# Routing most of the last mixture of experts during the attention ahead of it

## What was changed

The first 28 tiles (14 batches) are now routed within the attention. After the second maxima split of a batch, GpSimd computes layer norm and gate scores of the batch before it, with elementwise products and halving sums (`score`). In the last batch VectorE picks the experts and computes the places (`choose`, `places`), with one TensorE job between, and GpSimd issues 28 scatters. Full slots come first in the sorted buffer, then one partial slot for each expert, then further ones; the slots are 40 instead of 39, and 21 of them are full and known without the last tiles. The weights of the mixture are read in the last batch. The sorted rows hold x, its mean and its reciprocal deviation (132 words, before 260), and VectorE normalizes each slot in the loop (`rows_of`). The last 4 tiles are normalized, scored and placed by VectorE and TensorE between slots 1 and 9 (five pieces of VectorE work), and GpSimd scatters them ahead of the store of slot 10.

```diff
@@ -27,8 +27,10 @@
 E = 8
 CAP = B * S // E
 HID = 4 * D
-SLOTS = T + E - 1
-ROW = 2 * D + 4
+SLOTS = T + E
+ROW = D + 4
+TE = T - 2 * QT
+SURE = TE - E + 1
...
+                        if not follow and g == 1 and kt == 0:
+                            do.choose()
+                        if not follow and g == 1 and kt == 7:
+                            job(do.places, b, par)
...
+            def halve(t, n):
+
+                while n > 1:
+                    n //= 2
+                    st.link(g_.tensor_tensor(t[:, :, 0:n], t[:, :, 0:n], t[:, :, n:2 * n], ALU.add))
+
+            def score(b):
+
+                pool.wait_ge(x_final, b + 1)
+                pool.sem_inc(pool_passed, 1)
+                at = slice(QT * b, QT * b + QT)
+                x, mean, rstd = X[:, at, :], k.XR[:, at, D], k.XR[:, at, D + 1]
+                st.link(g_.tensor_tensor(sq[:, :, 0:D // 2], x[:, :, 0:D // 2], x[:, :, D // 2:D], ALU.add))
+                halve(sq[:, :, :], D // 2)
+                st.link(g_.tensor_scalar(mean, sq[:, :, 0], 1.0 / D, 0.0, ALU.mult, ALU.add))
+                st.link(g_.tensor_tensor(cen[:, :, :], x, over(mean, D), ALU.subtract))
+                st.link(g_.tensor_tensor(sq[:, :, :], cen[:, :, :], cen[:, :, :], ALU.mult))
+                halve(sq[:, :, :], D)
+                st.link(g_.tensor_scalar(spread[:, :], sq[:, :, 0], 1.0 / D, EPS, ALU.mult, ALU.add))
+                st.link(g_.tensor_tensor(rstd, spread[:, :], k.mhalf[:, 0:QT], ALU.pow))
+                st.link(g_.tensor_tensor(cen[:, :, :], cen[:, :, :], over(rstd, D), ALU.mult))
+                for q in range(QT):
+                    st.add(g_.tensor_tensor(prod[:, q, :, :], rows(cen[:, q, :], E),
+                                            wgb[:, :].rearrange("p (d e) -> p e d", e=E), ALU.mult))
+                st.after()
+                each = prod[:, :, :, :].rearrange("p q e d -> p (q e) d")
+                halve(each, D)
+                st.link(g_.tensor_tensor(lg[:, at, :], prod[:, :, :, 0], rows(k.bg[:, :], QT), ALU.add))
+                st.restart()
+                pool.sem_inc(lg_ready, 1)
...
+            split_bias()
+            pool.wait_ge(wgb_in, 16 * 2)
             for b in range(1, B - 1):
                 spread_values(b + 1, (b + 1) % 2)
                 split_maxima(2 * b + 1)
                 if b + 3 < B:
                     split_keys(b + 3)
                 split_maxima(2 * b + 2)
+                score(b - 1)
             split_maxima(2 * B - 1)
             pool.wait_ge(k.keys_out, 48 * (B - 2))
+            pool.wait_ge(halves, 16 * 4)
+            pool.wait_ge(pos_ready, 1)
+            for j in range(TE):
+                g_.indirect_dma_start(out=k.sorted[:, :], out_offset=bass.IndirectOffsetOnAxis(posi[:, j:j + 1], 0),
+                                      in_=k.XR[:, j, :], in_offset=None).then_inc(k.sorted_in, 16)
...
+            sp.wait_ge(pv_done, KT * HG * (B - 1))
+            sp.wait_ge(k.keys_out, 48 * (B - 2))
+            for dst, src in ((k.w1[:, :, :], a["L1_ffn_W1"].rearrange("e d h -> d e h")),
+                             (k.w2[:, :, :, :].rearrange("p e c d -> p (e c) d"),
+                              a["L1_ffn_W2"].rearrange("e (c p) d -> p (e c) d", p=P)),
+                             (k.b1T[:, :, :], a["L1_ffn_b1"].rearrange("e (c p) -> p e c", p=P)),
+                             (k.wg[:, :], a["L1_ffn_Wg"])):
+                sp.dma_start(dst, src).then_inc(e_in, 16)
             sp.wait_ge(guard_in, 64 * B)
+            sp.wait_ge(e_in, 16 * 4)
...
+            def places(job, buf):
+                pe.wait_ge(e_consts, 1)
+                pe.wait_ge(cum_ready, 1)
+                work(job)
+                total = cum[0] if (TE - 1).bit_length() % 2 else cum[1]
+                t.matmul(buf[:, 0:E], k.all1[:, :], total[:, TE - 1, :], start=True, stop=True)
+                o = buf[:, WIN:WIN + TE * E]
+                t.matmul(o, k.before[:, :], ohb[:, :, :].rearrange("p j e -> p (j e)"), start=True, stop=False)
+                t.matmul(o[:, E:TE * E], k.all1[:, :], total[:, 0:TE - 1, :].rearrange("p j e -> p (j e)"),
+                         start=False, stop=True).then_inc(work_ready, 1)
...
+            def choose():
+
+                dve.wait_ge(lg_ready, TE // QT)
+                dve.wait_ge(e_consts, 1)
+                chosen(v, st, lg, mx, k.rank, ohb, TE)
+                running(v, st, ohb, cum, TE)
+                dve.sem_inc(cum_ready, 1)
+
+            def places(job, buf):
+
+                dve.wait_ge(work_ready, job + 1)
+                cnt, loc = buf[:, 0:E], buf[:, WIN:WIN + TE * E].rearrange("p (j e) -> p j e", e=E)
+                st.link(v.tensor_tensor(more[:, :, :], over(cnt, TE), rows(steps[:, :], E), ALU.is_ge))
+                st.link(v.tensor_reduce(whole[:, :], more[:, :, :], AX.X, ALU.add))
+                st.link(v.tensor_tensor(upto[:, :, :], rows(whole[:, :], E), k.tri[:, :, :], ALU.mult))
+                st.link(v.tensor_reduce(ends[:, :], upto[:, :, :], AX.X, ALU.add))
+                st.link(v.tensor_tensor(base_[:, :], ends[:, :], whole[:, :], ALU.subtract))
+                st.link(v.tensor_scalar(base_[:, :], base_[:, :], float(P), None, ALU.mult))
+                st.link(v.tensor_scalar(whole[:, :], whole[:, :], float(P), None, ALU.mult))
+                st.link(v.tensor_tensor(k.rest[:, :], cnt, whole[:, :], ALU.subtract))
+                st.link(v.tensor_copy(k.full[:, :], ends[:, E - 1:E]))
+                st.link(v.tensor_scalar(k.partial[:, :], k.number[:, :], k.full[:, 0:1], float(P), ALU.add, ALU.mult))
+                st.link(v.tensor_tensor(shift[:, :], k.partial[:, :], whole[:, :], ALU.subtract))
+                st.link(v.tensor_tensor(shift[:, :], shift[:, :], base_[:, :], ALU.subtract))
+                st.link(v.tensor_tensor(tmp[:, :, :], loc, rows(whole[:, :], TE), ALU.is_ge))
+                st.link(v.tensor_tensor(tmp[:, :, :], tmp[:, :, :], rows(shift[:, :], TE), ALU.mult))
+                st.link(v.tensor_tensor(tmp[:, :, :], loc, tmp[:, :, :], ALU.add))
+                dve.sem_inc(work_read, 1)
+                st.link(v.tensor_tensor(tmp[:, :, :], tmp[:, :, :], rows(base_[:, :], TE), ALU.add))
+                st.link(v.tensor_tensor(tmp[:, :, :], tmp[:, :, :], ohb[:, :, :], ALU.mult))
+                st.link(v.tensor_reduce(pos[:, :], tmp[:, :, :], AX.X, ALU.add))
+                st.link(v.tensor_copy(posi[:, :], pos[:, :]))
+                dve.sem_inc(pos_ready, 1)
...
+def chosen(v, st, lg, mx, rank, ohb, n):
+
+    st.link(v.tensor_reduce(mx[:, :], lg[:, :, :], AX.X, ALU.max))
+    st.link(v.tensor_tensor(lg[:, :, :], lg[:, :, :], over(mx[:, :], E), ALU.is_equal))
+    st.link(v.tensor_tensor(lg[:, :, :], lg[:, :, :], rows(rank[:, :], n), ALU.mult))
+    st.link(v.tensor_reduce(mx[:, :], lg[:, :, :], AX.X, ALU.max))
+    st.link(v.tensor_tensor(ohb[:, :, :], lg[:, :, :], over(mx[:, :], E), ALU.is_equal))
+
+
+def running(v, st, ohb, cum, tiles):
+
+    src, n = ohb, 1
+    while n < tiles:
+        dst = cum[0] if src is not cum[0] else cum[1]
+        st.add(v.tensor_copy(dst[:, 0:n, :], src[:, 0:n, :]))
+        st.link(v.tensor_tensor(dst[:, n:tiles, :], src[:, n:tiles, :], src[:, 0:tiles - n, :], ALU.add))
+        src, n = dst, 2 * n
...
+            sp.wait_ge(k.sorted_in, 16 * TE)
             for s in range(SLOTS):
+                if s == SURE:
+                    sp.wait_ge(k.sorted_in, 16 * T)
...
+            pool.wait_ge(var_ready, 1)
+            st.link(g_.tensor_tensor(XR[:, TE:T, D + 1], var[:, :], k.mhalf[:, 0:LT], ALU.pow))
+            pool.sem_inc(rstd_ready, 1)
             out = k.out.rearrange("b s d -> (b s) d")
             for s in range(SLOTS):
+                if s == LATE:
+                    pool.wait_ge(pos_ready, 1)
+                    for j in range(LT):
+                        g_.indirect_dma_start(out=k.sorted[:, :], out_offset=bass.IndirectOffsetOnAxis(posi[:, j:j + 1], 0),
+                                              in_=XR[:, TE + j, :], in_offset=None).then_inc(k.sorted_in, 16)
...
+            def rows_of(s):
+
+                dve.wait_ge(x_in[s % XB], nth(s, XB))
+                if s >= XN:
+                    dve.wait_ge(xt_ready, s - XN + 1)
+                x = xs[s % XB]
+                v.tensor_scalar(xn[s % XN][:, :], x[:, 0:D], x[:, D:D + 1], x[:, D + 1:D + 2], ALU.subtract, ALU.mult
+                                ).then_inc(xn_ready, 1)
...
+            slab(0)
+            slab(1)
+            late_sums()
+            for s in range(XN - 1):
+                rows_of(s)
+            late_rows()
+            late = {2: late_turned, 4: late_choice, 6: late_counts, 7: late_places, 9: late_who}
             for s in range(SLOTS):
+                if s + XN - 1 < SLOTS:
+                    rows_of(s + XN - 1)
                 if s + 2 < SLOTS:
                     slab(s + 2)
                 finish(s)
```

(160 more changed lines are left out.)

217 lines of the change are left out of this document (59 added, 158 removed).

## The program it belongs to

```python
# x: (16, 256, 128); context: (16, 1601, 96)
x = x + tanh(g_xattn[1]) * attention(layernorm(x), context)   # 16 heads
h = layernorm(x)
gate_scores = h @ Wg + bg                      # 8 experts
top1 = argmax(gate_scores, axis=-1)
hid = relu(h @ W1[top1] + b1[top1])            # 128 -> 512
y = hid @ W2[top1] + b2[top1]                  # 512 -> 128
out = x + tanh(g_ffn[1]) * y
```

## Baseline

| what | value |
|---|---|
| median of 3 runs | 2861.34 us (2854.84 to 2862.76) |
| profiled execution | 2868.78 us, its span 2866.8 us |
| TensorE, VectorE, ScalarE, GpSimd busy over the span | 2391.9, 2180.8, 2107.9, 1280.6 us |
| TensorE, ScalarE, GpSimd busy in 2000 to 2400 us (attention) | 385.3, 364.8, 124.8 us |
| VectorE busy in 2000 to 2400, 2600 to 2640, 2640 to 2680 us | 384.2, 28.0, 6.6 us |
| first mixture work of VectorE | at 2675.10 us |
| 32 scatters into the sorted buffer, issued by GpSimd (L2378) | from 2722.55 to 2761.68 us |
| first and last layer-one product of the 39 slots (L2526) | at 2768.18 and 2853.27 us |
| granted TensorE clock in 2670 to 2680, 2680 to 2760, 2800 to 2867 us | 0.73, 0.50, 0.94 |
| weights of the experts read by two transfers of 2048 KB | landing 9.2 us after issue (median) |

### Its profile

One profiled execution on the slowest core, in us unless ns is written; L12 is line 12 of the kernel. 1 busy time (PEld: TensorE's weight loads), 2 busy tenths in 40 slices (PEclk: granted clock), 3 DMA queues, 4 the chain that ended last, 5 costly groups with the idle time before them and its releaser, 6 DMA issues. The chain is left out here.

```text
span 2866.8 us, 61230 instructions
## 1 busy us (share of the span) xinstructions
PE 2391.9 (83%) x19829; PEld 1254.5 (44%) x19829; DVE 2180.8 (76%) x7977; ACT 2107.9 (74%) x3547; POOL 1280.6 (45%) x1753
## 2 busy tenths in 40 slices
PE   7958888888888888766878689999999999999538
PEld 5735555555555555544622123333333333333337
DVE  8828887788887888715745699999999999996413
ACT  5749888888989898823412159989999998999325
POOL 1427777777777777722300152232332222200154
PEclk9988988999889988888978779999999999999669
DMA  8820000000000000054251123434444434330222
GB/s 242 263 95 3 22 14 14 16 14 14 14 13 14 17 21 14 7 193 144 41 138 35 46 79 105 97 99 97 108 106 104 105 99 100 94 61 3 60 97 67
DMA packets 163685, 205.77 MB, mean 72 GB/s; under 512 B 78812, under 2 KB 131330, under 8 KB 163350
## 3 DMA queue, kind: packets, MB, share of 16 engines
q1 hardware_dynamic: 152998, 161.80, 22.2%
q0 software_dynamic: 10352, 39.92, 4.0%
HBM read 135.19 MB, written 66.60 MB: 70 GB/s over the span
## 5 line engine op out<-in xcount | busy, mean ns | idle before, releaser
L2170 ACT ACTIVATE pb<-sps 128x512 f32<-128x512 f32 (+1 forms) x1664 | 897.8, 597 | 137.3 <-PE sps L2112 120.6
L2195 DVE TENSOR_REDUCE mx<-wps 128x2 f32<-128x1024 f32 x768 | 886.1, 1219 | 33.1 <-PE wps L2082 24.4
L1076 DVE MAX8 cand<-sc 128x8 f32<-128x46 f32 (+1 forms) x4480 | 602.9, 199 | 137.5 <-issue 77.9
L2127 PE MATMUL ops<-pb,va 128*9 128x256 f32 x6656 | 515.8, 382 | 9.5 <-issue 2.6
L852 PE MATMUL scores<-ctxT,qT 97*128 97x512 f32 (+1 forms) x1024 | 437.2, 576 | 80.5 <-ACT sc L964 69.5
L852 PEld LDWEIGHTS scores<-ctxT,qT 97*128 97x128 f32 x1024 | 206.8, 212 | 318.2 <-issue 218.4
L735 POOL TENSOR_TENSOR prf<-sc,prf 128x1601 f32<-128x1601 f32 x64 | 229.8, 3590 | 126.9 <-ACT prf L971 126.9
L827 PE MATMUL misc<-diag,prs 128*128 128x128 f32 (+1 forms) x1664 | 237.9, 300 | 7.0 <-issue 6.1
L735 POOL TENSOR_TENSOR prs<-sc,prs 128x1601 f32<-128x1601 f32 x64 | 230.6, 3604 | 16.8 <-ACT prs L971 13.8
L827 PEld LDWEIGHTS misc<-diag,prs 128*128 128x128 f32 (+1 forms) x1664 | 217.2, 207 | 17.3 <-issue 13.9
L2127 PEld LDWEIGHTS ops<-pb,va 128*9 128x9 f32 x6656 | 99.6, 89 | 253.3 <-ACT pb L2170 180.4
(11 more groups left out here) (407 smaller groups left out, 4071.0 us busy)
## 6 DMA issues: line engine op xcount, KB each, us to landing
FO<-keys SPq DMA_DIRECT2D x392, 50.0 KB
XX<-keys SPq DMA_DIRECT2D x392, 50.0 KB
ctxn<-in_ctx_dram SPq DMA_DIRECT2D x32, 576.0 KB
keys<-kpb POOLq DMA_DIRECT2D x42, 400.2 KB, 3.5
toep<-kernpad SPq DMA_DIRECT2D x8, 2048.0 KB, 14.9
values<-s_vs SPq DMA_DIRECT2D x16, 832.0 KB, 6.0
XX<-values SPq DMA_DIRECT2D x16, 832.0 KB, 4.5
keysf<-s_kf SPq DMA_DIRECT2D x16, 800.5 KB
```

The costliest lines, as they stand in the source:

```text
L1076: st.add(v.max(cand[s % 2][:, 8 + n:8 + n + 7 * NP + 1:NP], sc[s % 4][:, c:c + w]))
L2127: ins = t.matmul(ops[VW * i:VW * i + DH1 + 1, 0:S], va[par][0:kn(kt), kt, 4 * g + i, :], pb[(UNITS * g + 2 * kt + i % 2) % 8][0:kn(kt), i ...
L2170: nc.scalar.activation(pb[(UNITS * g + u) % 8][0:rows_, :, :], sps[(UNITS * g + u) % SB][0:rows_, :, :], ACT.Exp).then_inc(p_ready, 1)
L2195: v.tensor_reduce(mx4[:, m // 2, :, 2 * g + m % 2, c], both, AX.X, ALU.max).then_inc(work_read, 1)
```

## Measured

Run time went down by 2.3%.

The changed kernel takes 2798.22 us (median of 4 runs, 2790.94 to 2803.36) against 2862.05 us for the kernel before (median of 4 runs, 2854.84 to 2873.24): ratio 0.9771, with a 95% interval from 0.9742 to 0.9800. The gain is 64 us where 73 were forecast.

What follows compares the result with a forecast made beforehand. The scatter was taken as the new floor, with the first transpose 80 us earlier and 7 us given back: 2861 - 80 + 7 = 2788 us, between 2776 and 2812.

Steps and rivals of the forecast that it cites:

- TensorE nearly unused: Serial stretch from the start of the mixture to the first slot's transpose: 92.1 us with TensorE hardly working, nearly all movable.
- the scoring fits beside the attention: On GpSimd between two maxima splits: scoring a batch takes 18 to 20 us, within 28 us of idling.
- the forecast's case for a slower kernel: Strided products and short sums at half rate: scoring 36 us, splits 8 to 9 us late, 2908 us; slower had chance 0.07.
- the attention does not react to GpSimd's load: In the second attention: the period of the batches does not seem to react to what GpSimd does.
- the entry is paced by the scatter and comes 80 us earlier: Entry to the mixture: 28 scatters at 1.26 us each last until 2681.5, first transpose near 2687, 80 us earlier.
- choice and places: After the last maxima split: choosing 5 us, TensorE's job about 8 us into the group, places 7 more, ready near 2646.
- the landing and the read of a slot: Between last scatter and first transpose: landing adds 2.5 us, reading a slot another 2.6 to 3.
- the late routing and a fortieth slot cost 7 us: In the slot loop: fortieth slot 2.2 us; routing four tiles between slots and four scatters about 5 us in all.

## Afterwards

### Why the forecast was right, and where its terms were off

The time was forecast at 2788 us with a range of 2776 to 2812, faster; it came out at 2798.2, faster, inside the range. The gain was 64 us instead of 73.

The main cause of the gain is the one forecast. Before, 92 us passed between the start of the mixture and the first transpose of a slot, in which 32 tiles were normalized, scored, counted and scattered. The forecast called TensorE nearly unused there; that is too strong, since it was busy for 21.2 of the 92 us, at a granted clock of 0.50, and for nearly all of the 19 us of the scoring. It is idle for the 40 us of the scatters. In the kernel before (columns as PE, PEld, DVE, ACT, POOL busy, granted clock, DMA share, GB/s):

```profile
2680.00:2720.00 40.00, 20.74 (x99) 19.83 (x99) 20.10 (x95) 4.68 (x8) 8.86 (x9) 0.50 0.36 90
2720.00:2760.00 40.00, 0.00 (x0) 0.00 (x0) 3.74 (x12) 0.00 (x0) 28.61 (x30) 0.50 0.27 96
```

The scoring left TensorE for GpSimd with the change. Now the scoring of 28 tiles and their choice, and most of their scatters, run while the attention runs. The layer-one products begin 62.9 us after the last split of the maxima instead of 138.3, which is 75.5 us earlier. With the scatters alone put back behind the attention the kernel took 2825.7 us, 36 to 40 us below the kernel before (medians 2862.05 and 2865.38) and 27.5 above the changed kernel: the first part comes from hiding scoring and choice, less what the late tiles and the fortieth slot cost, the second from hiding the scatters. The rows are half as wide now, but that brought nothing to the scatters: they are issued every 1.26 us with 132 words as with 260.

*That the scoring fits beside the attention: right.* It was sized at 18 to 20 us from GpSimd's time for 1601 elements and for a small operation, in a gap of 28 us; it takes 20.4 us and leaves 7.4. The batch still takes 62.5 us. The products with the gate weights ran slower than that rate: 5.69 us for 2 x 1024 elements is 2.8 ns each, where a packed operation takes 3.25 us for 1601, 2.0 ns each. They read the gate weights with a step of 8 words. The Trainium skill, "GPSIMD Engine Reference", section "Performance pitfalls for Q7 kernels", says that reads whose step is over 8 bytes cost about half as much again. Here it is 37% more, the same direction, but no run changed the step alone. The sums of these products took 6.07 us for 2032 elements in 7 operations, and the forecast's rates give 6.1. So neither ran at half rate, which was the forecast's case for a slower kernel: 36 us of scoring, every split 8 to 9 us late, 2908 us. The wait that this case named is real: with the scoring done twice, 40 us of it, a batch took 72.8 us and the kernel 2940.6, since TensorE waited up to 8.8 us per batch for the split that came late.

*That the attention does not react to GpSimd's load: right.* VectorE's reduction of 1024 elements took 1217 ns on average, 1219 before, with GpSimd busy for 234.5 of 400 us instead of 124.8. These reductions read PSUM. The Trainium skill, "SBUF — State Buffer", section "SBUF: two separate sides", says that the two engines hold each other up only in VectorE's two-port modes or when it has two SBUF inputs; by that rule this reduction is not concerned, and the trace agrees.

*That the entry is paced by the scatter and comes 80 us earlier: 4 us too much, and in the end not the scatter's pace alone.* The first transpose came 61.6 us after the last split instead of 137.4, 75.7 us earlier. The places were ready sooner than forecast, since choice and places took 3.9 and 5.9 us instead of 5 and 7: the scatters began 14.5 us after the last split, forecast about 16, and held the old pace. But the forecast put only the landing and the read of a slot behind them, 5.5 us, and it took 11.9 to the first transpose. The step that failed is that the mixture could begin when the last scatter was issued. The block of the attention, with scatters at its end, did not close until 7.5 us after the last of them, and every engine waited: last scatter issued at 2676.9, first instruction of the mixture at 2684.4. Then VectorE copied weights and summed up the late tiles for 4 us ahead of the first rows. With the closing step of that block left out (GpSimd does not let its own DMAs run dry there), VectorE began the mixture 2.6 us before the last scatter, the first product came 5.1 us behind it and 55.0 us after the last split, 7.8 us earlier, and the kernel took 2788.6 us. That the forecast missed by only 4 us is part luck: nearly 2 us came back from the shorter choice and places.

*That the late routing and a fortieth slot cost 7 us: too low, 11.7 measured.* With the four late tiles left out, 40 slots took 86.9 us from first to last layer-one product; with them 96.8. So the late routing cost 9.9 us instead of the 5 forecast. The slot cost its 2.2 us as forecast; with 0.3 us less in the first two slots, the 40 slots without late tiles took 1.8 us more than the old 39. VectorE copies the weights of every slot, and the late operations stand in front of those copies, each waiting for the one before; a piece of 12 operations let two slots begin 5.3 us apart instead of 2.2. Some 1.5 of the 9.9 us were the clock: behind this piece the granted clock was 0.61 for 4 us, while without the late tiles it stayed at 1.00 from the fourth slot on. The four scatters and their place ahead of a store do not show in the chain that ended last. The misses of the entry and of the loop, 4.3 and 4.7 us, make up the 9 us between the gain forecast and the gain measured.

### What to carry to other kernels

Work moved from a serial stretch to an engine that idles beside a full stage is free up to a length that can be read ahead: the idle time between two of that engine's duties, less its other work there. Above that most of the rest shows up once per round: with the scoring doubled, 20 us came on top, 7.4 of them still fitted in, and each round grew by 10.3. What is moved to the end of a phase has to be costed with the closing of the phase, and small operations put between the steps of a pipeline cost it wherever they stand ahead of a copy that the next step needs, even if the engine is idle for half the time on average (VectorE was busy for 24.8 of 50 us in the later slots).

### What was not expected of the hardware

- The end of the attention's block took 7.53 us from the last GpSimd DMA on, the same in the changed kernel and in the one without the four late tiles. The transfers were over before: from 2678 to 2684 us the DMA engines moved 0 GB/s and still nothing began. With no scatter ahead of it the same change of phases took 0.5 us. What GpSimd does in these 6 us was not tried.
- At 2627.4 us, when the choice on VectorE had begun beside it with operations on two SBUF inputs, two of GpSimd's 16-element operations took 0.35 and 0.34 us instead of 0.22 and 0.20, in four traces alike. It cost nothing here; a batch full of such operations beside the scoring was not tried.
- TensorE's granted clock was 0.93 from 2668 to 2673 us, where TensorE was busy for 1.86 of the 5 us, and 0.50 (1.2 GHz) from 2673 to 2677, after its last product of the attention had ended at 2671.6. It was still 0.50 when the first slot began, as it had been before the change; the first eight layer-one products took 2.05 us instead of the 0.89 of most later slots.
